# Squares of the batch-norm deviations moved to ScalarE in two halves, and the index tables of the edge stage made two scatter batches sooner

**Profile.** The page is one execution under the profiler, slowest core; times in us unless marked ns, Lnnn a source line. Parts: engine busy times, 40 slices in busy tenths (PEclk is TensorE's granted clock), DMA queues, the critical chain, the costliest instruction groups (busy, mean ns, idle before and its releaser), DMA issues. The chain is left out here.

```text
span 2266.5 us, 43810 instructions
## 1 busy us (share of the span) xinstructions
PE 1802.6 (80%) x11566; PEld 1350.6 (60%) x11567; DVE 1307.2 (58%) x3171; ACT 1281.3 (57%) x2327; POOL 1648.4 (73%) x1707
## 2 busy tenths in 40 slices
PE   1540388888886999999959888899889888888884
PEld 1540266666663555655547777677777777776773
DVE  8999699999993554112434444444444444444444
ACT  4110699999991000001127767677676776767763
POOL 1777777777777777777777777777777777777772
PEclk8555699999998999999857777867776777777875
DMA  9112101111111111111122222222222222222224
GB/s 298 30 26 72 26 15 31 27 27 31 27 27 40 31 27 30 27 27 30 27 59 65 68 64 66 64 66 67 64 67 64 67 66 65 66 65 66 66 65 38
DMA packets 199388, 121.81 MB, mean 54 GB/s; under 512 B 146943, under 2 KB 184687, under 8 KB 199284
## 3 DMA queue, kind: packets, MB, share of 16 engines
q0 software_dynamic: 54416, 72.15, 12.7%
q1 hardware_dynamic: 141652, 47.64, 9.6%
q10 hardware_dynamic: 3216, 0.82, 0.2%
HBM read 89.52 MB, written 30.95 MB: 53 GB/s over the span
## 5 line engine op out<-in xcount | busy, mean ns | idle before, releaser
L382 POOL DMA_INDIRECT table_e<-payload,edge_at x806 | 802.0, 995 | 293.9 <-issue 245.0
L412 POOL DMA_INDIRECT adj<-table_q,adj x832 | 786.6, 945 | 273.8 <-issue 263.9
L1088 PE MATMUL ps<-arena 128*128 128x416 bf16 (+1 forms) x1960 | 355.7, 337 | 180.7 <-DVE arena L608 111.8
L1274 PE MATMUL ps<-adj 68*128 68x256 f32 x832 | 374.2, 541 | 109.5 <-ACT adj L999 106.4
L1088 PEld LDWEIGHTS ps<-arena 128*128 128x128 bf16 x1960 | 256.2, 136 | 280.0 <-issue 220.6
L806 DVE TENSOR_TENSOR ps<-ps,adj 128x512 f32<-128x512 f32 x208 | 145.4, 699 | 341.6 <-DMA adj<-table_q,adj 332.2
L1277 PEld LDWEIGHTS ps<-adj 128*128 128x128 bf16 x2496 | 238.5, 124 | 102.1 <-issue 54.1
L1288 PEld LDWEIGHTS ps<-adj 128*128 128x128 f32 x1664 | 266.5, 242 | 37.8 <-issue 34.1
L1288 PE MATMUL ps<-adj 128*128 128x64 f32 x1664 | 273.9, 321 | 11.6 <-DVE adj L827 7.2
L1277 PE MATMUL ps<-adj 128*128 x2496 | 281.6, 267 | 0.0
L1274 PEld LDWEIGHTS ps<-adj 68*128 68x128 f32 x832 | 165.9, 247 | 133.8 <-ACT adj L999 90.3
(11 more groups left out here) (225 smaller groups left out, 2514.1 us busy)
## 6 DMA issues: line engine op xcount, KB each, us to landing
table_e<-arena SPq DMA_DIRECT2D x1, 14144.0 KB, 47.4
adj<-table_e SPq DMA_DIRECT2D x208, 68.0 KB
payload<-in_edges SPq DMA_DIRECT2D x62, 221.0 KB, 2.6
adj<-table_q,adj POOLq DMA_INDIRECT x832
table_e<-payload,edge_at POOLq DMA_INDIRECT x806, 2.2
table_q<-adj SPq DMA_DIRECT2D x6, 256.0 KB, 3.5
arena<-in_x ACTq DMA_DIRECT2D x1, 800.0 KB, 5.4
out_x<-arena SPq DMA_DIRECT2D x1, 448.0 KB
```

The costliest lines, as they stand in the source:

```text
L382: g.indirect_dma_start(out=table_e, out_offset=bass.IndirectOffsetOnAxis(ap=at, axis=0), in_=payload[:, b, c, :], in_offset=None).then_inc ...
L412: g.indirect_dma_start(out=pair_of("gq", k % 2, 512)[:, P * c:P * (c + 1)], out_offset=None, in_=table_q, in_offset=bass.IndirectOffsetOnA ...
L1088: last = mm(adj_acc(b, h), low, oh_mv[:, slot, WIN * lo:WIN * hi], start=start, stop=stop)
L1274: mm(bank(4 + 3 * b)[:, P * c:P * (c + 2)], pair_of("et", b, 2 * P)[0:2 * PAYLOAD, P * (c // 2):P * (c // 2 + 1)], w_edge, start=True, sto ...
```

**Starting point.**

| what | value |
|---|---|
| time, median of 3 runs | 2264.31 us (2263.38 to 2265.33) |
| profiled execution | 2268.31 us, span 2266.5 us |
| busy: TensorE, VectorE, ScalarE, GpSimd | 80%, 58%, 57%, 73% |
| chain that ended last, largest shares | GpSimd gathers L412 32%, issue 13% |
| L382 scatters: 806, mean | 995 ns |
| L412 gathers: 832, mean | 945 ns |
| idle before the first gathers of groups 3 to 6 (at 1187.35, 1192.71, 1198.05 and 1203.59 us) | 3.92, 0.68, 0.64, 0.85 us |
| ScalarE activation of 128x512 f32 (L1006), mean | 597 ns |

**Reference program.**

```python
z = jnp.concatenate([node_attrs[source], node_attrs[target], edge_attrs], axis=-1)
h = jax.nn.sigmoid(z @ W_f + b_f) * jax.nn.softplus(z @ W_s + b_s)
message = jax.ops.segment_sum(h, source, num_segments=node_attrs.shape[0])
mean = jnp.mean(message, axis=0)
var = jnp.mean((message - mean) ** 2, axis=0)
normed = (message - mean) * jax.lax.rsqrt(var + BN_EPS) * gamma + beta
return node_attrs + normed
```

**Patch.** The program moves the two index tables ahead of the last two of the 62 scatter batches (26 of 806 DMAs). In the batch norm, the deviations are made in two halves of 14 and 11 tiles; ScalarE squares each half as it comes, and VectorE reduces the halves into two rows, which TensorE adds with one product more.

```diff
-            move(EARLY + 4, BATCHES)
+            move(EARLY + 4, BATCHES - 2)
 
             pool.wait_ge(s_used, LAYERS * GROUPS + 2)
             g.iota(M["lane"].rearrange("p (n c) -> p n c", c=4), pattern=[[1, P], [0, 4]], base=0, channel_multiplier=0)
             g.iota(M["span_no"], pattern=[[1, SPANS]], base=0, channel_multiplier=0).then_inc(s_io3, 1)
+            move(BATCHES - 2, BATCHES)
             pool.wait_ge(s_pq, 16 * GROUPS)
...
-            link(dve.tensor_tensor(msg, sums, bn[:, 0:1, :].broadcast_to(wide), ALU.add))
-            link(dve.tensor_tensor(ts, msg, msg, ALU.mult))
-            dve.tensor_reduce(bn[:, 2, :], ts[:, 0:TILES - 1, :].rearrange("p t f -> p f t"), AX.X, ALU.add).then_inc(s_sq, 1)
+            for lo, hi in HALVES:
+                dve.tensor_tensor(msg[:, lo:hi, :], sums[:, lo:hi, :], bn[:, 0:1, :].broadcast_to([P, hi - lo, FEAT]),
+                                  ALU.add).then_inc(s_dev, 1)
+            for h, (lo, hi) in enumerate(HALVES):
+                v.wait_ge(s_dsq, h + 1)
+                last = dve.tensor_reduce(bn[:, 2 - h, :], ts[:, lo:min(hi, TILES - 1), :].rearrange("p t f -> p f t"), AX.X, ALU.add)
+            last.then_inc(s_sq, 1)
...
+            msg = M["msg"].rearrange("p (t f) -> p t f", f=FEAT)
+            for h, (lo, hi) in enumerate(HALVES):
+                act.wait_ge(s_dev, h + 1)
+                a.activation(ts[:, lo:hi, :], msg[:, lo:hi, :], ACT.Square).then_inc(s_dsq, 1)
             act.wait_ge(s_bnv, 1)
             a.activation(bn[:, 2, :], bn[:, 1, :], ACT.Sqrt).then_inc(s_bns, 1)
...
             mm(bank(7, FEAT), ones[:, :], bn[:, 2, :], start=True, stop=False)
+            mm(bank(7, FEAT), ones[:, :], bn[:, 1, :], start=False, stop=False)
             mm(bank(7, FEAT), ones[0:LAST, :], ts[0:LAST, TILES - 1, :], start=False, stop=True).then_inc(s_sqs, 1)
```

**Forecast.** GpSimd was taken to set the pace, first by scatters, then by gathers leading the last chain; at the tail every step counts. About 2.2 us from tables and 0.9 from the tail, together about 3, gave 2261.4 us (2258.7 to 2264.2).

**Effect.** About level: a run takes 0.15% less time than it did.

The kernel with the change takes 2260.56 us, median of 20 runs (2259.72 to 2262.87); beside it the kernel before took 2264.22 us, median of 20 (2261.50 to 2266.77). The ratio is 0.9985, 95% interval 0.9978 to 0.9992: 3.66 us less, by the interval 1.8 to 5.0. The profiled execution took 2260.00 us, its span is 2258.2 us. The two profiled spans lie 8.3 us apart, more than the medians, since the profiled execution of before (2268.31 us) was longer than any of its 20 timed runs.

A forecast was written before the change was run, and what follows sets the result against it.

The forecast's parts named there:

- no change beyond 0.2%: Whole kernel: time stays within 0.2% of before, chance 0.79; faster by more 0.15, slower by more 0.06.
- 2.2 us for the tables: GpSimd's gathers: 4.9 us of vanished waits pay back the 2.7 us delay, leaving about 2.2 us through to the end.
- The price of the delay: Last scatters on GpSimd: early tables push the last scatter, first load and first gather about 2.4 to 2.7 us later.
- The waits, 4.9 us: Third to sixth gather groups: waits of 3.92, 0.68, 0.64 and 0.85 us, 4.9 over the usual 0.30 each, should vanish.
- The first group's addition: First gather group: its addition comes about 2.8 us sooner than before, in spite of the later payload load.
- The scatters beside the moved table work: Last scatters on GpSimd: those running beside the moved table work may be slower by some tenths.
- The tail, 0.9 us: Batch norm at the end: 4.85 us with handoffs instead of 6.45, less 0.69 for the added product, leaves 0.9 gained.
- The added product: Batch norm tail on TensorE: one product more costs about 0.69 us, as its like does.
- ScalarE's table load stays hidden: Batch norm tail: the square root's table load stays hidden under the reductions.
- The strongest way to slower: First group still held by TensorE's and VectorE's work: 2.7 us delay not paid back, scatters lose 1.5 more; 2267.6 us.

The follow-up runs named there:

- the first trace: The kernel before, unchanged, in the first of its five profiled executions: 4.93 us of waits, execution time 2268.31 us.

**Why the prediction was right, and which of its terms were mis-sized.**

The main cause of the 3.66 us: with the two index tables made 26 scatters sooner, GpSimd's first gather groups no longer wait for VectorE's additions. Those waits were 1.98 to 4.93 us in five traces of the kernel before, 3.81 in the mean, and none in any of five traces with early tables; the delay of the scatters takes 2.26 us of that back, which leaves 1.55. Read in one piece, from the end of the 780th scatter, behind which the tables now stand, to the first gather of the ninth group, the kernel before took 82.66 us in the mean of five traces, and four traces with one pair made early took 81.23: 1.43 less. The batch norm's tail brings another 1.10 us in every trace with ScalarE's squares. By the traces that is 3.81 - 2.26 + 1.10 = 2.65 us, against 3.66 measured (1.8 to 5.0 by the interval). Which stage holds the remaining 1.0, if it is real, stays open: the 780th scatter ended at 1132.1 to 1134.1 us with late tables and at 1133.2 to 1134.2 with early ones, and from the ninth group on the gathers took 1010.7 to 1012.4 us with late tables and 1010.8 to 1011.8 with early ones. With only the tables moved the kernel took 2263.52 us and with only the batch norm changed 2263.99, beside 2265.55 of before: 2.0 and 1.6 us less, each uncertain by about 2.

**The time.** 2261.4 us was predicted (2258.7 to 2264.2) and 2260.56 measured; no change beyond 0.2% was the likeliest case, and 0.15% came. That it came so close is in part luck: the terms given, 2.2 us for the tables and 0.9 for the tail, make 2261.2 and not 2261.4, the traces bear out 1.55 and 1.10 for them, and 1.0 us of the measured gain belongs to no term.

**The price of the delay, 2.4 to 2.7 us: right in kind, a little too high.** The pair costs GpSimd 2.26 us ahead of the last scatters. With three more pairs written there, the first gather came 7.58 us later still and the kernel took 2269.33 us beside 2264.75 of before: nothing behind it gives the delay back. At the old place the same work cost nothing. When the pair was written there once more, it filled GpSimd's wait for the first payload, and the kernel stayed at 2262.24 us beside 2265.55 of before, 3.3 less.

**The waits, 4.9 us, which should vanish: they vanished, but the term was mis-sized.** The 4.9 us came from one execution, in which TensorE's granted clock was 0.50 of full speed (1.2 of 2.4 GHz) until 1200 us. In another the clock was 0.67 from 1175 us and 1.00 from 1180 us, and the waits came to 1.98. TensorE's products for the first groups stand between the tables and the addition that lets the next gather go: a pair of a group's matmuls of 256 columns took 1.22 us at the low level and 0.70 at the high one. In the first trace the clock had been at 0.50 since 1130 us, with TensorE busy all through 1130 to 1145; in all five it stayed there while TensorE had no matmul between 1155 and 1165 us and four between 1165 and 1175, and it came up at different times once the first groups ran. So the gain of about 2.2 us that the prediction left for this part is about 1.5 in the mean. A trace of the kernel with only the batch norm changed, where the tables come late too, had 2.01 us of waits; with it the mean of six is 3.51, and the gain about 1.25. The waits are also one part of what makes the kernel's time vary: the timed runs of before spread over 5.3 us, those after over 3.2. The first group's addition, which was to come 2.8 us sooner, came 5.2 us sooner in the profiled execution (1180.73 us, before 1185.90), and it now waits for the gathered rows.

**The scatters beside the moved table work, slower by some tenths: wrong, but for 0.1 us.** While VectorE worked on the tables, from 1159.5 to 1162.7 us, they took 0.95 to 0.96 us, as elsewhere; one scatter beside VectorE's first step on them (1155.63 to 1156.26 us) took 1.06.

```profile
1156.04 1.06 POOL L382 DMA_INDIRECT table_e<-payload,edge_at  x1 [0.30 <-issue]
...
1159.93 0.96 POOL L382 DMA_INDIRECT table_e<-payload,edge_at  x1 [0.30 <-issue]
```

Those that slowed more, to 1.29 to 1.50 us, ran a few us sooner, beside VectorE's subtractions of two operands in SBUF (its additions between them read one operand from PSUM), as they did in the kernel before. They are not where the gain comes from: the last 26 scatters lost 1.0 to 2.3 us in five traces of the kernel before and 1.4 to 2.0 in five with early tables. The Trainium skill, "SBUF — State Buffer", section "Who interferes with whom", says that a VectorE instruction with two SBUF inputs contends with GpSimd's reads, and one with at most one SBUF input, outside the two-port modes, doesn't. The trace agrees as far as it goes: the table work's large pieces read one operand, from PSUM, and the scatter from 1159.93 us beside them took 0.96. The first step reads one operand in SBUF and the scatter beside it lost 0.1 us; the trace doesn't show in which mode that step ran. But three scatters between 1147.1 and 1150.6 us ran at 0.95 to 0.96 beside two-operand work as well, which no run here explains.

**The tail, 0.9 us: right, the terms nearly so.** From the first deviation to the first product 1.6 us were to go, and 1.54 went (6.49 to 4.95). The added product was put at 0.69 us, as the first product of the row takes; between two others it adds 0.43. In sum the tail is 1.10 us shorter. With VectorE squaring the two halves itself, the stretch from the first deviation to the variance was 8.21 us, longer than the 7.83 of before, so the gain is ScalarE's work beside VectorE's and not the cut.

**ScalarE's table load stays hidden: right.** It ran from 2245.33 to 2246.61 us, right behind the second square, while VectorE still reduced; the root could start only at 2249.55.

```profile
2245.33 1.28 ACT L1052 ACT_TABLE_LOAD   x1
```

The Trainium skill, "ScalarE: Activation LUTs", section "What ACT_TABLE_LOAD costs", gives 1283 ns for the load and 2.66 us with the drain for a switch of sets. The trace's 1.28 us agrees for the load. By an estimate from the page's longer figure it would have ended at 2247.99 us, still before the root was due.

**The strongest way to slower didn't come about.** It held the first group back by the work of TensorE and VectorE on the tables. That work ended at 1162.65 us, 8.8 us before the first payload load was issued at 1171.41.

**What to carry to other kernels.**

A small piece of work on the engine that sets the pace can stand at the cheapest place for that engine and still be wrong there: the two tables cost GpSimd nothing behind its last scatter, but VectorE and TensorE had 7 us of work that hung on them (1155.63 to 1162.65 us in the kernel after). Look for what a result releases, and weigh the wait that it ends (3.8 us) against the delay of the pacing engine where it would go (2.3 us). Before such a wait is put into a sum, read it in several executions, above all where an engine stands in it whose clock isn't steady. And when one engine does a chain of large steps at the end of a kernel, cut the step that another engine can do beside it; the cut alone lengthened the chain.

**What the runs showed of the hardware.**

TensorE's granted clock differs between executions of one and the same kernel at the same place: after a stretch with hardly a matmul, five executions had 0.50, 1.00, 0.50, 0.64 and 0.56 of full speed between 1180 and 1186 us. The waits behind it were 4.93, 1.98, 4.85, 3.61 and 3.67 us. In a row of three products of 64 columns the middle one adds 0.43 us to the chain, where the first takes 0.69 and the last 0.63. A scatter that takes 0.95 to 0.96 us took up to 1.50 beside VectorE's subtractions of two operands in SBUF, and how many slowed differed between executions: the last 26 scatters of the kernel before lost 1.0 to 2.3 us.
